# Attention scores as 64-row tiles for pairs of heads, row maxima transposed before their split, and a new order of steps

### What is the reference?

```
# each layer: 16 heads of 16 features, 512 queries (256 a core), 512 keys
q = rope(layernorm(x) @ Wq.T + bq); k = rope(ctx @ Wk.T + bk); v = ctx @ Wv.T + bv   # layer 1: no rope
attn = softmax(where(mask, q @ k.T * 16 ** -0.5, -inf))        # per head
x = x + tanh(g_xattn) * ((attn @ v).reshape(B, L, 256) @ Wp.T + bp)
x = x + tanh(g_ffn) * ffn(layernorm(x))
```

### What was edited?

The two heads that lie one above the other are now both taken from one batch, and a score matmul contracts only the 64 rows of its own head, so `q_op` is one array without zeros and neighbouring matmuls of SC use the upper and the lower 64 rows and write to different banks. QS is made and drained in two halves of one bank each, in all 128 rows. The maxima are transposed as they are; ScalarE negates and rounds them into the high part, VectorE takes the remainder after that (ML), and each part goes out with a DMA of its own. In the first layer's E the token gate goes into the last product. `ORDER` is a new sequence: among others the first QH comes ahead of SG.0, AB.0 lies among the first MAX steps, the loads of expert weights move, and LD.units4 stands behind the second attention.

```diff
...
-ON_DVE = (("KS", 0, 0, 0), ("KS", 1, 0, 0), ("QS", 0, 0), ("QS", 0, 1), ("QS", 1, 0))
-ON_DVE_QS = [e for e in ON_DVE if e[0] == "QS"]
+ON_DVE = (("KS", 0, 0, 0), ("KS", 1, 0, 0), ("QS", 0, 0, 1), ("QS", 1, 0, 1))
...
-    "kp.0.0.0 N.0 kp.0.0.1 KP.0.0 QP.0.0 T.0 qp.0.0 KR.0.0 KH.0.0 v.0.0.0 SG.0 QR.0.0 KS.0.0.0 QH.0.0 KS.0.0.1 v.0.0.1 "
-    "LD.masks V.0.0 QS.0.0 kp.0.1.0 kp.0.1.1 AB.0 "
-
-    "MAX.0.0.0.0 MAX.0.0.0.1 MAX.0.0.1.0 SG.1 MAX.0.0.1.1 MAX.0.0.2.0 MAX.0.0.2.1 MAX.0.0.3.0 MAX.0.0.3.1 M.0.0 KP.0.1 "
...
-    "MAX.1.2.0.1 M.1.1 UP.8 LD.units4 SC.1.0.3 MAX.1.2.1.0 MAX.1.2.1.1 PV.1.0.2 MAX.1.2.2.0 PV.1.0.3 MAX.1.2.2.1 MAX.1.2.3.0 "
...
+    "N.0 kp.0.0.0 kp.0.0.1 KP.0.0 QP.0.0 T.0 qp.0.0 KR.0.0 QR.0.0 KH.0.0 v.0.0.0 QH.0.0 v.0.0.1 V.0.0 KS.0.0.0 QS.0.0.0 "
+    "QS.0.0.1 KS.0.0.1 MAX.0.0.0.0 AB.0 MAX.0.0.0.1 kp.0.1.0 MAX.0.0.1.0 kp.0.1.1 MAX.0.0.1.1 MAX.0.0.2.0 MAX.0.0.2.1 "
+    "MAX.0.0.3.0 SG.0 MAX.0.0.3.1 MAX.0.1.0.0 MAX.0.1.0.1 M.0.0 v.0.1.0 ML.0.0 KP.0.1 QP.0.1 qp.0.1 LW.k KR.0.1 SG.1 "
+    "MAX.0.1.1.0 QR.0.1 KH.0.1 QH.0.1 v.0.1.1 MAX.0.1.1.1 V.0.1 AB.1 KP.1.0 SC.0.0.0 LW.q MAX.0.1.2.0 KS.0.1.0 MAX.0.1.2.1 "
+    "LD.masks KP.1.1 SC.0.0.1 MAX.0.1.3.0 MAX.0.1.3.1 PV.0.0.0 QS.0.1.0 M.0.1 ML.0.1 SC.0.0.2 MAX.0.2.0.0 MAX.0.2.0.1 PV.0.0.1 "
+    "MK SC.0.0.3 MAX.0.2.1.0 PV.0.0.2 MAX.0.2.1.1 MAX.0.2.2.0 PV.0.0.3 QS.0.1.1 E.0.0 SC.0.1.0 MAX.0.2.2.1 SC.0.1.1 KS.0.1.1 "
+    "LD.units0 UP.0 MAX.0.2.3.0 MAX.0.2.3.1 SC.0.1.2 PV.0.1.0 M.0.2 SC.0.1.3 MAX.0.3.0.0 PV.0.1.1 MAX.0.3.0.1 ML.0.2 "
...
+    "PV.1.2.3 E.1.1 SC.1.3.2 PV.1.3.0 SC.1.3.3 OF.1.0 PV.1.3.1 UP.9 PV.1.3.2 PV.1.3.3 E.1.2 op.1.0 E.1.3 OF.1.1 op.1.1 OP.1.0 "
+    "LD.units4 OP.1.1 N.3 T.3 U1.0 U1.1 RT U1.2 D1.0 U1.3 QP.1.1 U1.4 D1.1 GATE U1.5 D1.2 D1.3 U1.6 U1.7 D1.4 D1.5 U1.8 D1.6 "
+    "U1.9 D1.7 D1.8 D1.9 "
...
-        if kind in ("KS", "SC", "U0", "QS", "U1") or kind == "kp" and e[3] == 0:
+        if kind in ("KS", "SC", "U0", "U1") or kind == "kp" and e[3] == 0:
...
-        elif kind in ("MAX", "op", "D0", "qp") or kind == "D1" and e[1] < UNITS - 1 or kind == "v" and e[3] == 0:
+        elif kind in ("MAX", "QS", "op", "D0", "qp") or kind == "D1" and e[1] < UNITS - 1 or kind == "v" and e[3] == 0:
...
-            probs = sb("probs", [P, PROB_SLOTS, IN_BATCH, Q], F32, under)
+            probs = sb("probs", [P, PROB_SLOTS, 2, 2, Q], F32, under)
...
-        q_op = sb("q_op", [P, 2, GROUPS, Q], F32R)
+        q_op = sb("q_op", [P, GROUPS, Q], F32R)
...
-        m_parts = sb("m_parts", [P, 2, 2, IN_BATCH * QT])
-        m_rows = sb("m_rows", [2 * IN_BATCH * QT, 2, P])
+        m_rows = sb("m_rows", [IN_BATCH * QT, 2, 2, P], F32R)
...
-                if e[0] == "M":
-                    _, l, b = e
+                if e[0] in ("M", "ML"):
+                    part, l, b = ("M", "ML").index(e[0]), *e[1:]
                     n = BATCHES * l + b
-                    wait_free(sp, e)
-                    ft, a = divmod(b, 2)
-                    rows_n = IN_BATCH * QT
-                    for j in range(2):
-                        r = STACK * a + SUM_ROWS + j
-                        load(q_op[r:r + 1, a, IN_BATCH * ft:IN_BATCH * (ft + 1), :].rearrange("p i (t n) -> p (i t) n", n=P).bitcast(F32),
-                             m_rows[rows_n * j:rows_n * (j + 1), n % 2, :], mrow_in[n % 2])
+                    if part == 0:
+                        sp.wait_ge(mhi_ok, n + 1)
+                    else:
+                        wait_free(sp, ("M", l, b))
+                    r = SUM_ROWS + part
+                    load(q_op[r:r + STACK + 1:STACK, 2 * b:2 * b + 2, :].rearrange("p g (t n) -> p (g t) n", n=P).bitcast(F32),
+                         m_rows[:, n % 2, part, :].bitcast(F32), mrow_in[n % 2])
...
-            def stack_queries(l, ft):
-                key = ("QS", l, ft)
-                o = before(key).rearrange("p b (h n) -> p (b h) n", h=2)
+            def stack_queries(l, ft, half):
+                key = ("QS", l, ft, half)
+                o = before(key).rearrange("p (h n) -> p h n", h=2)
                 pe.wait_ge(qlo_ok, 2 * l + ft + 1)
-                for i in range(IN_BATCH):
-                    pe.matmul(o[:, i, :], sel[:, QHI, i, :], q_hi[:, :], start=True, stop=False)
-                    mm = pe.matmul(o[:, i, :], sel[:, QLO, i, :], q_lo[:, :], start=False, stop=True)
+                for j in range(2):
+                    i = 2 * half + j
+                    pe.matmul(o[:, j, :], sel[:, QHI, i, :], q_hi[:, :], start=True, stop=False)
+                    mm = pe.matmul(o[:, j, :], sel[:, QLO, i, :], q_lo[:, :], start=False, stop=True)
...
-                ft, a = divmod(b, 2)
-                return a, IN_BATCH * ft + i
+                g, a = divmod(i, 2)
+                return slice(STACK * a, STACK * (a + 1)), a, 2 * b + g
 
             def max_scores(l, b, i, t):
                 key = ("MAX", l, b, i, t)
-                a, g = head(b, i)
+                half, _, g = head(b, i)
                 o = before(key)
-                if b % 2 == 0 and i == 0 and t == 0:
-
-                    pe.wait_ge(zeros_ok, 2)
-                    wait_free(pe, ("KS", l, b // 2, 0))
-                    wait_free(pe, ("KS", l, b // 2, 1))
-                    wait_free(pe, ("QS", l, b // 2))
-                filled(pe.matmul(o, q_op[:, a, g, t * P:(t + 1) * P], k_op[:, g, :], start=True, stop=True), key)
+                if i == 0 and t == 0:
+                    wait_free(pe, ("KS", l, b // 2, b % 2))
+                    wait_free(pe, ("QS", l, b // 2, b % 2))
+                filled(pe.matmul(o, q_op[half, g, t * P:(t + 1) * P], k_op[half, g, :], start=True, stop=True), key)
 
             def max_rows(l, b):
                 o = before(("M", l, b))
-                n = BATCHES * l + b
-                pe.wait_ge(mparts_ok, n + 1)
-                filled(pe.transpose(o[0:2 * IN_BATCH * QT, 0:P], m_parts[:, n % 2, :, :].rearrange("p j r -> p (j r)"), ident[:, :]), ("M", l, b))
+                for i in range(IN_BATCH):
+                    for t in range(QT):
+                        wait_free(pe, ("MAX", l, b, i, t))
+                n = IN_BATCH * QT
+                filled(pe.transpose(o[0:n, 0:P], max_q[:, l, n * b:n * (b + 1)], ident[:, :]), ("M", l, b))
...
-                    a, g = head(b, i)
-                    mm = pe.matmul(o[:, i // 2, (i % 2) * Q:(i % 2 + 1) * Q], k_op[:, g, kt * P:(kt + 1) * P],
-                                   q_op[:, a, g, :], start=(l == 0), stop=(l == 0 or i % 2 == 1))
+                    half, a, g = head(b, i)
+                    mm = pe.matmul(o[:, a, (i // 2) * Q:(i // 2 + 1) * Q], k_op[half, g, kt * P:(kt + 1) * P],
+                                   q_op[half, g, :], start=(l == 0), stop=(l == 0 or i >= 2))
...
-                    mm = pe.matmul(o[32 * i:32 * i + VW, :], values[:, kt, IN_BATCH * b + i, :], probs[:, s % PROB_SLOTS, i, :],
+                    mm = pe.matmul(o[32 * i:32 * i + VW, :], values[:, kt, IN_BATCH * b + i, :], probs[:, s % PROB_SLOTS, i % 2, i // 2, :],
...
-                    l, ft = a
+                    l, ft, half = a
+                    if e in ON_DVE:
+                        continue
                     wait_full(act, e)
-                    for h in range(2):
-                        half = slice(STACK * h, STACK * (h + 1))
-                        ins = act.copy(q_op[half, h, IN_BATCH * ft:IN_BATCH * (ft + 1), :], view(e)[half].rearrange("p b (h n) -> p (b h) n", h=2))
-                        if e in ON_DVE:
-
-                            ins.then_inc(q_half, 1)
-                            break
-                    else:
-                        drained(ins, e)
+                    g = IN_BATCH * ft + 2 * half
+                    drained(act.copy(q_op[:, g:g + 2, :], view(e).rearrange("p (h n) -> p h n", h=2)), e)
...
-                    drained(act.copy(m_rows[:, n % 2, :], view(e)[0:2 * IN_BATCH * QT, 0:P]), e)
+                    act.activation(m_rows[:, n % 2, 0, :], view(e)[0:IN_BATCH * QT, 0:P], ACT.Identity, scale=-1.0).then_inc(mhi_ok, 1)
...
-            dve.memset(q_op[STACK:, 0, :, :].bitcast(F32), 0.0).then_inc(zeros_ok, 1)
...
-                src = ident[:, :].rearrange("p (a i d) -> p i a d", a=2, i=IN_BATCH)
+                src = ident[:, :].rearrange("p (i a d) -> p i a d", a=2, i=IN_BATCH)
...
-                    l, ft = a
+                    l, ft, half = a
                     wait_full(dve, e)
-                    half = slice(STACK, 2 * STACK)
-                    ins = dve.tensor_copy(q_op[half, 1, IN_BATCH * ft:IN_BATCH * (ft + 1), :], view(e)[half].rearrange("p b (h n) -> p (b h) n", h=2))
-
-                    ins.then_inc(q_half, 1)
-                    dve.wait_ge(q_half, 2 * (ON_DVE_QS.index(e) + 1))
-                    dve.sem_inc(region_free[uses[e][0]], 1)
+                    g = IN_BATCH * ft + 2 * half
```

(40 more changed lines are left out.)

### What does the profiler show before the change?

The page is one execution under the profiler, slowest core; times in us unless marked ns, Lnnn a source line. Parts: engine busy times, 40 slices in busy tenths (PEclk is TensorE's granted clock), DMA queues, the critical chain, the costliest instruction groups (busy, mean ns, idle before and its releaser), DMA issues.

```text
span 203.1 us, 2968 instructions; the slowest of 8 cores (197.2 to 203.1 us)
## 1 busy us (share of the span) xinstructions
PE 165.1 (81%) x1035; PEld 115.1 (57%) x1035; DVE 126.7 (62%) x295; ACT 86.7 (43%) x127; POOL 87.4 (43%) x64
## 2 busy tenths in 40 slices
PE   7568258699899699789597889769999939996994
PEld 2155143258554465479474557425565529996993
DVE  4255555977869841567973786867810253798884
ACT  2021704015874577259305654324667333423440
POOL 8012480009995495453629904605800011432450
PEclk9859957579999999999969999999999988999999
DMA  5999406000026007071060000051000000000001
GB/s 100 294 194 305 157 0 207 2 2 3 0 79 237 0 8 254 3 200 59 0 211 0 0 0 2 0 142 72 1 5 0 0 0 3 0 0 5 0 0 52
DMA packets 9022, 13.19 MB, mean 65 GB/s; under 512 B 816, under 2 KB 5296, under 8 KB 9008
## 3 DMA queue, kind: packets, MB, share of 16 engines
q1 hardware_dynamic: 9008, 13.01, 22.0%
HBM read 12.68 MB, written 0.26 MB: 64 GB/s over the span
## 4 chain that ended last, share of the span: by engine, by line
PE 38%; DVE 23%; DMA 13%; issue 11%; ACT 5%; SPq 4%; POOL 3%; POOLq 1%; DVEq 0%
DMA stage<-in_w1T 7%; PE ps L477 5%; PE ps L499 5%; DVE sq L1134 4%; PE ps L515 4%; SPq L321 4%; DMA stage<-in_units 4%; DVE junk L1024 3%; PE ps L493 3%; PE ps L398 3%; PE ps L458 3%; DMA q_op<-m_rows 2%; DVE q_lo L994 2%; DVE m_parts L1035 2%; DVE hid_hi L1087 2%
## 5 line engine op out<-in xcount | busy, mean ns | idle before, releaser
L477 PE MATMUL ps<-k_op,q_op 128*128 128x512 f32 x64 | 29.1, 486 | 2.7 <-DVE max_q L1024 1.3
L499 PE MATMUL ps<-q_op,k_op 128*128 128x256 f32 x128 | 24.0, 312 | 2.5 <-DMA q_op<-m_rows 1.9
L1024 DVE CUSTOM_DVE_ANT_0 junk<-ps,m_key 128x512 bf16<-128x512 f32 x32 | 21.5, 689 | 6.6 <-PE ps L477 6.1
L1024 DVE CUSTOM_DVE_ANT_0 junk<-ps,m_add_q 128x512 bf16<-128x512 f32 x32 | 21.1, 689 | 6.0 <-PE ps L477 5.9
L499 PEld LDWEIGHTS ps<-q_op,k_op 128*128 128x128 f32 x128 | 18.5, 189 | 7.0 <-DMA q_op<-m_rows 2.4
L813 ACT ACTIVATE probs<-ps 128x1024 f32<-128x1024 f32 x16 | 16.3, 1025 | 13.7 <-PE ps L499 13.6
L1249 POOL TENSOR_TENSOR hid<-sq,hid 128x512 fp32r<-128x512 f32 x9 | 11.6, 1288 | 20.5 <-ACT hid L885 20.5
L477 PEld LDWEIGHTS ps<-k_op,q_op 128*128 128x128 f32 x64 | 12.1, 195 | 14.2 <-DVE max_q L1024 9.3
L515 PE MATMUL ps<-probs,values 128*17 128x256 f32 x256 | 18.5, 383 | 0.1
L813 ACT ACTIVATE probs<-ps,key_bias 128x1024 f32<-128x1024 f32 x16 | 17.0, 1117 | 2.9 <-PE ps L499 2.9
L1219 POOL TENSOR_TENSOR rstd<-var_e,consts 128x2 f32<-128x2 f32 x4 | 2.9, 715 | 32.0 <-DVE var_e L911 32.0
(11 more groups left out here) (160 smaller groups left out, 361.9 us busy)
## 6 DMA issues: line engine op xcount, KB each, us to landing
stage<-in_units SPq DMA_DIRECT2D x5, 1024.0 KB, 7.0
stage<-in_w1T SPq DMA_DIRECT2D x1, 1024.0 KB, 13.5
stage<-in_w2T SPq DMA_DIRECT2D x1, 1024.0 KB, 15.6
w_att<-in_l_wk SPq DMA_DIRECT2D x2, 256.0 KB, 4.0
ctx_t<-in_ctxT SPq DMA_DIRECT2D x1, 512.0 KB, 6.5
rope_keys<-in_tab_k SPq DMA_DIRECT2D x1, 512.0 KB, 8.4
w_att<-in_l_wq SPq DMA_DIRECT2D x2, 256.0 KB, 8.5
w_att<-in_l_wv SPq DMA_DIRECT2D x2, 256.0 KB, 8.6
```

The costliest lines, as they stand in the source:

```text
L477: filled(pe.matmul(o, q_op[:, a, g, t * P:(t + 1) * P], k_op[:, g, :], start=True, stop=True), key)
L499: mm = pe.matmul(o[:, i // 2, (i % 2) * Q:(i % 2 + 1) * Q], k_op[:, g, kt * P:(kt + 1) * P], q_op[:, a, g, :], start=(l == 0), stop=(l == ...
L1024: drained(dve.tensor_tensor_reduce(junk[:, len(maxima) % 2, :], view(e), mask, 1.0, LOWEST, ALU.add, ALU.max, max_q[:, l, col:col + 1]), e)
```

### How fast was the old version?

| what | value |
|---|---|
| time, median of 3 runs | 203.22 us (203.13 to 204.21) |
| profiled execution, slowest core | span 203.1 us (cores 197.2 to 203.1) |
| TensorE busy | 165.1 us (81%), granted clock 0.933 on average |
| VectorE busy | 126.7 us (62%) |
| ScalarE busy | 86.7 us (43%) |
| GpSimd busy | 87.4 us (43%) |
| chain that ended last | PE 38%, DVE 23%, DMA 13%, issue 11%, ACT 5% |

### Faster or slower?

Change in run time: -5.1%.

The changed kernel takes 193.12 us (median of 4 runs, 192.21 to 193.91) against 203.18 us (202.78 to 204.21) for the kernel before: ratio 0.9494, 95% interval 0.9447 to 0.9541, so 10 us faster. (Executions in which one die ran at a lower clock are left out where they can be told apart; for two of the experiment kernels too few are left for a ratio, and their traces are read by stretches instead.)

A forecast was written before the change was run, and what follows sets the result against it. Bounds: the opening's serial chain, then VectorE's maxima, and TensorE at each attention's end. Gains of 9 (opening), 3 (row halves), 2 (expert load) and perhaps 2 (GpSimd delay), against 2 lost, gave -14 to -15 us: 188.5 us, range 181 to 196.

The forecast's parts named there:

- The opening: Start to first score matmul: signs of w1 and GpSimd's product leave the query chain, queries drain in halves; about 9 us gained.
- The lead is kept: After the opening: its 9 us count in full; the slower case, gain eaten during the maxima, about 206 us, slower 0.04.
- Less GpSimd delay before the feed-forward part: Before the first feed-forward part: less delay from GpSimd may give 2 us more.
- New overlaps among the first maxima: First maxima: GpSimd's products, now there, collide with VectorE; with waits of a new order, about 2 us lost.
- The last expert load: It leaves the time in which a row of maxima took 5.08 us to land; 2 us gained.
- Two heads overlapping in separate row halves: SC's four matmuls, 0.48 us: full overlap saves 0.24 per SC, 7.7 us over 32, of which 3 counted.

### Why was the prediction right in time, and wrong about the tiles?

The forecast was 188.5 us, 181 to 196, faster; the measured time is 193.1 us, a ratio of 0.9494 to the kernel before. The main cause of the gain that the runs show is the new order of steps, which takes two VectorE instructions out of overlaps with GpSimd and one ScalarE step out of the queries' way. With only two steps moved in the old kernel, its 128-row tiles, drains and splits untouched, it took 196.2 us (ratio 0.9624), 7.7 us less than before. The changed kernel with its score matmuls put back to 128 rows took 188.4 us (ratio 0.9237). So another 7.8 us come from the rest of the order, the halved drains and the later split of the maxima together, which no run takes apart, and the 64-row tiles take 4.7 us back.

- **The opening, forecast 9 us: right.** The prediction read that the queries' rounding stood behind the signs of w1, and that the remainder behind it took 4.53 us beside a GpSimd product of 4.50 where 0.41 was normal. In the changed kernel the remainder takes 0.42 us, and the first score matmul starts 9.3 us earlier as a mean over cores; with the signs alone moved in the old kernel it started 7.3 us earlier. With the signs put back first in the changed kernel the remainder takes 4.53 us again. The Trainium skill, page "SBUF — State Buffer", section "Who interferes with whom", says that a VectorE instruction with two inputs in SBUF contends with a GpSimd instruction that reads SBUF, and calls the port pair that they share an exclusive lock. The trace agrees: 4.53 beside 4.50 us.

- **The lead is kept: right.** With the signs alone moved in the old kernel, a profiled execution had the first score matmul 7.3 us earlier and ended 7.3 us earlier, as means over cores (192.5 against 199.8 us), though the runs of that kernel spread too far for a verdict by time.

- **Less GpSimd delay before the feed-forward part, forecast 2 us: right engine, wrong place, and half of what came.** Nothing was won ahead of that part. Inside it VectorE's rounding of a hidden tile fell from 2.58 to 0.42 us, as GpSimd's split of expert weights no longer lies beside it, and TensorE's 2.49 us wait behind it fell to 0.32; the part shrank by 4.0 us. With that split moved in the old kernel as well as the signs, the part took 15.2 us instead of 18.8 with the signs alone, but the kernel ended only 1.4 us earlier as a mean over cores, since later stretches grew.

- **New overlaps among the first maxima, forecast 2 us lost: they did not come.** The second remainder of the queries took 0.94 us beside GpSimd, 0.90 before, and the maxima kept 689 ns with the GpSimd product of 4.51 us beside them.

- **The last expert load, forecast 2 us: not found as a gain.** The prediction expected a row of maxima to land sooner once the last load of expert weights was out of the way. The landing has left the chain of all eight cores, and TensorE's wait of 1.9 us for it is gone, but the attention of layer 1 became 2.4 us longer, not shorter. With 128 rows put back it became 0.95 us shorter than before the change; that is what the whole stretch gave without the tiles, and the load's share in it was not tried.

- **Two heads overlapping in separate row halves, forecast 3 us gained: wrong in sign, the step that failed.** The prediction took the 0.48 us of four score matmuls to shrink toward half and priced the tile by matmul time alone. Four took 0.43 us, that is 107 ns each for 256 columns, a column per cycle at 2.4 GHz and so one after the other. And the tiles cost more than they gave: with every score matmul over 128 rows again, all else as changed, the kernel took 188.4 us, 4.7 less. Most of that is the clock. In the first maxima of layer 1, where TensorE waits in between for VectorE and ScalarE, five of eight cores of the changed kernel fell to half clock (1.2 GHz, a granted clock of 0.50, for some 7 to 10 us), and the four with 0.74 over 20 us needed 53.1 us for that attention against 49.2 at full clock. With 128 rows all cores stayed at 2.4 GHz there, and with 128 rows in the maxima alone too, at 190.2 us. The rest, about 2 us, lies in the scores by key: mask matmuls behind 64-row matmuls took 0.54 us instead of 0.45, so mask and scores together took 0.97 us against 0.92. Over the 16 such pairs that is 0.8 us; what makes up the remainder was not traced.

  The Trainium skill, page "TensorE: Matmul & The Clock Gate", section "Packing small matmuls — row/col tiling", has tiles of different row groups run at the same time; here two 64-row halves did not, at 0.43 us for four matmuls. The Trainium skill also says in that section that a weight load overlaps with matmuls in flight only where the row group differs. The trace agrees in part: with 64-row matmuls that stayed in the same half, put into the old kernel, four took 0.67 us, with alternating halves 0.43; but four 128-row matmuls, which share all their rows, took only 0.47. The Trainium skill, page "TensorEngine Tiling (Array Packing)", section "Key Properties", says that a change of tiling mode drains the engine. The 0.54 us fit this: mask matmuls took as long behind PV matmuls, which use part of the columns, with 128-row scores too.

What stays open: why two row halves did not overlap in this kernel, where PV's four column groups did (70 ns a matmul of 256 columns), was not tried; what makes up the 7.8 us between the old kernel with two steps moved and the changed kernel with 128 rows was not taken apart, though by means over cores 2.4 us of it lie ahead of the first score matmul and 1.6 in the attention of layer 1; the signs put back in the changed kernel gave 203.9 us or more, more than the 8.7 us of its later start explain, but in runs too scattered to size it; and the experts at the end became 0.6 us longer, unexplained.

The forecast time missed by 4.6 us, and the range held it: without the tiles, the kernel is at 188.4 us. That the number comes this near is partly chance, since errors cancelled: the tiles were put at 3 us gained and cost 4.7, while the feed-forward part gave 2 us more than forecast, the 2 us of new overlaps did not come, and 1.5 us behind the feed-forward part were not forecast.

### What carries over to other kernels?

Look first for an instruction that takes far longer than one of the same shape elsewhere in the trace: here 4.53 against 0.41 us, and 2.58 against 0.42, each beside a GpSimd instruction of about that length; moving two steps in the order gave 7.7 us. Before a matmul is narrowed to part of the array, read who sets the pace in that stretch: where TensorE waits anyway, narrower tiles save nothing, and here they lowered the clock, so the granted clock of each core belongs beside the matmul times. When several things change at once, undo them one at a time: the gain of this change hides a loss of 4.7 us inside it.

### What did the runs show of the hardware that was not expected?

- With 64-row score matmuls the granted clock fell where it did not with 128-row ones in the same order: 0.74 over 20 us on four cores against 1.00 on all eight. Which cores have the lowest mean clock differs between the four executions of the changed kernel, and in each of them the slowest core, which is the metric, is one of these (cores of one execution from 184.3 to 191.8 us).
- Four 64-row matmuls of 256 columns took 0.67 us in one half of the rows and 0.43 us in alternating halves; four over all 128 rows took 0.47 us. In the kernel before, which has all heads of a batch in one half, 64-row tiles alone made it 222.0 us, a ratio of 1.0851.
